# The second norm of an AdaLN attention and MoE layer: modulation moved behind the transpose

### What does this kernel compute?

```python
x = L0_attn_x                                   # (4, 1024, 256), f32
mod = (_silu(L0_c) @ L0_wmod).reshape(4, 6, 1, -1)
sa, ca, ga, sb, cb, gb = (mod[:, i] for i in range(6))
ga, gb = (sign(g) * max(|g|, 0.25) for g in (ga, gb))
h = _layernorm(x, axis=-1) * (1 + ca) + sa
x = x + ga * attention(h)       # 16 heads of 16, 4 sink keys and the last 128; masked where cols > rows + t_ctx - t
h = _layernorm(x, axis=-1) * (1 + cb) + sb      # the second norm
x = x + gb * moe(h)

def moe(x):                                     # 4096 tokens, E = 16 experts, M = 128, top 2
    shared = silu(x @ ws_gate) * (x @ ws_up) @ ws_down
    scores = sigmoid(x @ gate_w.T)
    topk_w, topk_idx = top_k(scores, 2); topk_w = topk_w / topk_w.sum(-1) * 2.5
    routed = sum over the two chosen experts of topk_w * (silu(x @ w_gate[e]) * (x @ w_up[e])) @ w_down[e]
    return routed + shared
```

### What was edited?

ACT now makes the normalised row tile `x_hat` in one activation (scale 1/std, bias -mean/std, the bias computed by DVE in `shifts_of`; tile 7 by DVE in `normalise_last`). PE transposes `x_hat` instead of `h_sb`. ACT's eviction of the transpose is two activations, one for each 128 columns, whose scale and bias are per-partition columns of 1 + cb and sb; those columns come from eight small matmuls more in the setup. The rows for the scatter are made apart: POOL writes `x_hat` times 1 + cb into `h_sb`, and DVE adds sb in place (`shift_row`), for all eight tiles, later than before. The modulation of the attention's own norm for the next batch (`at_modulate`) moves from DVE to ACT, except for the first batch.

```diff
                         in_=h_sb[:, j, :], in_offset=None).then_inc(scattered[j // 2], 16)
 
             def scale(b, j):
-                pool.wait_ge(S["x_centred"], scale_no(b, j) + 1)
-                pool.tensor_tensor(scaled[:, j, :], scaled[:, j, :], mbc(b, CB), ALU.mult).then_inc(S["x_scaled"], 1)
+
+                row = h_sb[:, j, 0:D]
+                if j < TPB - 1:
+                    pool.wait_ge(S["x_hat"], hat_no(b, j) + 1)
+                else:
+                    pool.wait_ge(S["x_hat_last"], b + 1)
+                if b > 0:
+                    pool.wait_ge(scattered[j // 2], b * (2 * 16 * TOPK))
+                pool.tensor_tensor(row, hat(j), mbc(b, CB), ALU.mult).then_inc(S["h_scaled"], 1)
+
+            def scatter_pair(j):
+                scatter(j)
+                scatter(j + 1)
 
             rsqrt(0, 0)
-            pool.wait_ge(S["ld_ws"], 48)
-            pool.wait_ge(S["mod_first"], 16)
-            scale(0, 0)
-            scale(0, 1)
             for b in range(B):
                 rsqrt(b, 1)
-                scale(b, 2)
-                scale(b, 3)
+                if b == 0:
+                    pool.wait_ge(S["ld_ws"], 48)
+                    pool.wait_ge(S["mod_first"], 16)
+                if b == 1:
+                    pool.wait_ge(S["mod_in"], 16 * (B - 1))
+                scale(b, 0)
+                scale(b, 1)
                 if b > 0:
                     pool.wait_ge(S["slots_ready"], b * GPB)
-                    scatter(GROUP)
-                scale(b, 4)
-                if b > 0:
-                    scatter(GROUP + 1)
-
+                    scatter_pair(GROUP)
                     pool.wait_ge(S["y_ps"], b * TPB)
                 pool.tensor_tensor(wsd_gated[:], wsd_sb[:], mbc(b, GB), ALU.mult).then_inc(S["wsd_ready"], 1)
+                scale(b, 2)
                 if b > 0:
-                    scatter(GROUP + 2)
-                scale(b, 5)
-                if b > 0:
-                    scatter(GROUP + 3)
+                    scatter_pair(GROUP + 2)
+                scale(b, 3)
                 if b + 1 < B:
                     last_norm(b + 1)
                 if b == 0:
                     rsqrt(b, 3)
-                scale(b, 6)
+                scale(b, 4)
+                scale(b, 5)
                 pool.wait_ge(S["slots_ready"], b * GPB + 1)
-                scatter(0)
-                scatter(1)
+                scatter_pair(0)
                 if b + 1 < B:
                     rsqrt(b + 1, 0)
                 rsqrt(b, 2)
-                if b + 1 < B:
-                    if b == 0:
-                        pool.wait_ge(S["mod_in"], 16 * (B - 1))
-                    scale(b + 1, 0)
-                    scale(b + 1, 1)
-                scatter(2)
-                scatter(3)
+                scale(b, 6)
+                scatter_pair(2)
+                scale(b, 7)
             for part in range(HALVES - 1, PARTS):
                 pool.wait_ge(S["slots_ready"], part + 1)
                 for i in range(PART):
...
 
             def h_copy(b, j):
                 act.wait_ge(S["tr_ps"], b * TPB + j + 1)
-                copy(ht[:, j % UNROLL, :, :].rearrange("p c n -> p (c n)"), bank[0][:, 0:D]).then_inc(S["tr_sb"], 1)
+                for c in range(C):
+                    last = act.activation(ht[:, j % UNROLL, c, :], bank[0][:, c * P:(c + 1) * P], ACT.Identity,
+                                          scale=mod_col[:, ds((3 * C + c) * B + b, 1)],
+                                          bias=mod_col[:, ds((2 * C + c) * B + b, 1)])
+                last.then_inc(S["tr_sb"], 1)
+
+            def at_modulate(b):
+                act.wait_ge(S["at_xnt"], b + 1)
+                for k in range(C):
+                    act.activation(at_ht[:, k, :], bank[7][:, k * P:(k + 1) * P], ACT.Identity,
+                                   scale=mod_col[:, ds((C + k) * B + b, 1)],
+                                   bias=mod_col[:, ds(k * B + b, 1)]).then_inc(S["at_h"], 1)
 
             def at_exp(b, g):
                 act.wait_ge(S["at_sub"], b * (HG + 1) + g + 1)
                 else:
                     copy(pt_sink[:], bank[PT_BANK[g]][0:H * SINKS, 0:P]).then_inc(S["at_pts"], 1)
 
-            def centre(b, j):
-                act.wait_ge(S["ln_veps"], norm_no(b, norm_of(b, j)))
+            def normalise(b, j):
+                act.wait_ge(S["shift_ready"], shifts.index(f"{norm_of(b, j)}{b}") + 1)
                 if b > 0:
-                    act.wait_ge(S["h_ready"], (b - 1) * TPB + j + 1)
-                act.activation(scaled[:, j, :], xcols(b * TPB + j), ACT.Identity, bias=less_mean[:, j:j + 1])\
-                    .then_inc(S["x_centred"], 1)
+                    act.wait_ge(S["h_scaled"], row_no(b - 1, j) + 1)
+                act.activation(x_hat[:, j, :], xcols(b * TPB + j), ACT.Identity, scale=rstd[:, j:j + 1],
+                               bias=shift[:, j:j + 1]).then_inc(S["x_hat"], 1)
 
             def second_keys(b, heads):
 
             second_keys(0, range(CH))
             own_values(0)
             act.wait_ge(ld_x[0], 16)
-            centre(0, 0)
-            centre(0, 1)
+            normalise(0, 0)
             act.wait_ge(S["setup_ps"], SMALL_GATE)
             copy(sm_ga[:], bank[1][0:NB, 0:D]).then_inc(S["sm_gate_sb"], 1)
             act.wait_ge(S["sm_sub"], 1)
             act.activation(sm_p[:], sm_p[:], ACT.Exp, scale=SCALE).then_inc(S["sm_exp"], 1)
+            act.wait_ge(S["cols_ready"], 2)
+            act.wait_ge(S["mod_out"], 16)
             for b in range(B):
                 if b > 0:
                     tanh(b, 0)
...
                 last.then_inc(S["setup_ps"], 1)
                 if n == 1:
                     at_tr(0)
+            for s in range(2 * C):
+                for k in range(C):
+                    last = mm(bank[3][:, s * B:(s + 1) * B], wmod_sb[:, k, (s + 3 * C) * P:(s + 3 * C + 1) * P],
+                              cond_t[:, k, :], start=(k == 0), stop=(k == C - 1))
+            last.then_inc(S["setup_ps"], 1)
             pe.wait_ge(S["ld_wqk"], 48)
             for k in range(C):
                 transpose(bank[1][:, C * 2 * NB + k * NE:C * 2 * NB + (k + 1) * NE], gate_in[:, k * P:(k + 1) * P])
...
             at_qkv(0)
 
             pe.wait_ge(S["sm_hr"], 3 * C)
+            pe.wait_ge(S["cols_ready"], 2)
             for b in range(B):
                 for k in range(C):
...
 
             def tr(b, j):
 
-                pe.wait_ge(S["h_ready"], b * TPB + j + 1)
+                if j < TPB - 1:
+                    pe.wait_ge(S["x_hat"], hat_no(b, j) + 1)
+                else:
+                    pe.wait_ge(S["x_hat_last"], b + 1)
                 for k in range(C):
-                    last = transpose(bank[0][:, k * P:(k + 1) * P], h_sb[:, j, k * P:(k + 1) * P])
+                    last = transpose(bank[0][:, k * P:(k + 1) * P], hat(j)[:, k * P:(k + 1) * P])
                 last.then_inc(S["tr_ps"], 1)
 
             def gate_up(b, j, first=False):
...
                     gate_up(b, 0, b == 0)
                     at_qkv(b)
                     act_tr(b, 0, b == 0)
+                else:
+                    pe.wait_ge(S["sm_sub"], 1)
                 tr(b, 0)
                 if b > 0:
                     down(b, 0, b == 0)
...
                     v.bn_aggr(mv[:, j, :], st[:, j, :]).then_inc(S["ln_ch"], 1)
                     ln.n += 1
                 dve.wait_ge(S["ln_ch"], ln.n)
-                if n != 2:
-                    v.tensor_scalar(less_mean[:, normed(b, n)], mv[:, normed(b, n), 0], -1.0, None, ALU.mult)\
-                        .then_inc(S["ln_ch"], 1)
-                    ln.n += 1
                 v.tensor_scalar(veps[:, normed(b, n)], mv[:, normed(b, n), 1], EPS, None, ALU.add)\
                     .then_inc(S["ln_veps"], 1)
 
-            def h_tile(b, j, first):
-                dve.wait_ge(S["ln_rstd"], norm_no(b, norm_of(b, j)))
-                if j == TPB - 1:
-                    v.scalar_tensor_tensor(centred[:, 0, :], xcols(b * TPB + j), mv[:, j, 0:1], mbc(b, CB),
-                                           ALU.subtract, ALU.mult).then_inc(S["h_cent"], 1)
-                if not first:
-
-                    dve.wait_ge(scattered[j // 2], b * (2 * 16 * TOPK))
-                if j == TPB - 1:
-                    wait_apart(dve, S["h_cent"], b + 1)
-                else:
-                    dve.wait_ge(S["x_scaled"], scale_no(b, j) + 1)
-                v.scalar_tensor_tensor(h_sb[:, j, 0:D], scaled[:, j, :] if j < TPB - 1 else centred[:, 0, :],
-                                       rstd[:, j:j + 1], mbc(b, SB_), ALU.mult, ALU.add).then_inc(S["h_ready"], 1)
+            def shifts_of(b, n):
+
+                r = normed(b, n)
+                dve.wait_ge(S["ln_rstd"], norm_no(b, n))
+                v.scalar_tensor_tensor(shift[:, r], mv[:, r, 0], -1.0, rstd[:, r], ALU.mult, ALU.mult)\
```

(100 more changed lines are left out.)

### What does the profiler show before the change?

One profiled execution on the slowest core, in us unless ns is written; L12 is line 12 of the kernel. 1 busy time (PEld: TensorE's weight loads), 2 busy tenths in 40 slices (PEclk: granted clock), 3 DMA queues, 4 the chain that ended last, 5 costly groups with the idle time before them and its releaser, 6 DMA issues.

```text
span 333.5 us, 5977 instructions
## 1 busy us (share of the span) xinstructions
PE 270.0 (81%) x1665; PEld 210.7 (63%) x1666; DVE 233.1 (70%) x900; ACT 164.6 (49%) x518; POOL 204.3 (61%) x255
## 2 busy tenths in 40 slices
PE   3997888898988988898975899999999999884000
PEld 3374457665756576665743799899999987773000
DVE  0467568997889878997897655654544787764990
ACT  4142372268335753368124266565655776654540
POOL 6614115847785587738755566556666688775981
PEclk9996999999999999999979599999999999998555
DMA  7939000124626539912266564455557788869693
GB/s 273 341 130 361 26 3 32 65 71 151 191 67 189 147 106 298 257 32 80 81 180 197 187 213 136 155 169 182 161 182 222 230 253 278 259 204 345 236 366 114
DMA packets 41437, 59.78 MB, mean 179 GB/s; under 512 B 5093, under 2 KB 29881, under 8 KB 41405
## 3 DMA queue, kind: packets, MB, share of 16 engines
q1 hardware_dynamic: 34312, 39.91, 40.3%
q0 software_dynamic: 6528, 17.90, 14.9%
q10 hardware_dynamic: 564, 1.59, 1.3%
HBM read 33.57 MB, written 25.80 MB: 178 GB/s over the span
## 4 chain that ended last, share of the span: by engine, by line
PE 52%; DVE 20%; issue 9%; POOL 7%; DMA 5%; ACT 4%; SPq 1%; POOLq 0%; DVEq 0%; ACTq 0%
PE bank L1253 13%; PE bank L914 7%; PE bank L1110 6%; PE bank L1263 6%; POOL ys L664 5%; PE bank L1051 4%; PE bank L1076 3%; DVE bank L1776 2%; PE bank L1130 2%; POOL xs L669 2%; PE bank L928 2%; DMA ys<-pt_win,row_i 2%; DMA ht<-in_L_attn_x_dram 2%; PE bank L957 2%; DVE h_sb L1396 1%
## 5 line engine op out<-in xcount | busy, mean ns | idle before, releaser
L609 POOL DMA_INDIRECT slots<-h_sb,slot_i x64 | 63.9, 999 | 29.6 <-issue 15.3
L1253 PE MATMUL bank<-ht,v_wide 128*128 128x128 f32 x576 | 78.0, 279 | 3.0 <-issue 3.0
L1253 PEld LDWEIGHTS bank<-ht,v_wide 128*128 128x128 f32 x576 | 71.8, 196 | 3.4 <-issue 3.3
L664 POOL DMA_INDIRECT ys<-pt_win,row_i x40 | 38.8, 970 | 25.4 <-ACT pt_win L692 14.9
L692 ACT ACTIVATE ht<-bank 128x256 f32<-128x256 f32 x104 | 39.7, 382 | 18.0 <-PE bank L914 10.4
L1765 DVE TENSOR_TENSOR act_t<-bank,sg 128x128 f32<-128x128 f32 x72 | 20.9, 290 | 38.9 <-ACT sg L861 22.5
L1263 PE MATMUL bank<-w_dn,act_t 128*128 x144 | 44.3, 390 | 0.8 <-issue 0.4
L1110 PE MATMUL bank<-w_route,ht 128*128 128x272 f32 x128 | 38.5, 425 | 6.5 <-ACT ht L692 4.5
L664 POOL DMA_INDIRECT ys<-y_more,row_i x32 | 30.9, 965 | 17.8 <-issue 9.9
L914 PE MATMUL bank<-ident,p_win 128*128 128x128 f32 x198 | 36.1, 278 | 3.4 <-issue 1.6
L914 PEld LDWEIGHTS bank<-ident,p_win 128*128 128x128 f32 x198 | 26.1, 143 | 19.0 <-issue 7.4
(11 more groups left out here) (263 smaller groups left out, 515.8 us busy)
## 6 DMA issues: line engine op xcount, KB each, us to landing
p_win<-slots SPq DMA_DIRECT2D x67, 129.0 KB
slots<-pads SPq DMA_DIRECT2D x28, 129.0 KB
xs<-in_L_attn_x_dram SPq DMA_DIRECT2D x3, 1024.0 KB
wmod_sb<-ys SPq DMA_DIRECT2D x12, 256.0 KB
w_gu<-ys SPq DMA_DIRECT2D x10, 256.0 KB, 2.8
mod_bc<-mod_rows_out SPq DMA_DIRECT2D x4, 512.0 KB, 5.4
w_dn<-in_L_ffn_w_down_dram SPq DMA_DIRECT2D x1, 2048.0 KB
h_sb<-ys SPq DMA_DIRECT2D x8, 256.0 KB
```

The source lines that it names most:

```text
L609: pool.indirect_dma_start(out=slots, out_offset=bass.IndirectOffsetOnAxis(ap=slot_i[:, k, j:j + 1], axis=0), in_=h_sb[:, j, :], in_offset= ...
L664: pool.indirect_dma_start(out=ys, out_offset=bass.IndirectOffsetOnAxis(ap=row_i[:, col:col + 1], axis=0), in_=y_sb[y], in_offset=None).the ...
L1253: last = mm(bank[2 + k % 2][:, half * P:(half + 1) * P], w_now[:, k, c, half * M:(half + 1) * M], ht[:, k, c, :], start=(c == 0), stop=(c ...
```

### What were the times without the change?

| | |
|---|---|
| time, median of 3 | 338.01 us (337.43 to 338.07) |
| the profiled execution | 335.28 us, span 333.5 us |
| mean granted clock of PE | 0.934 of full speed |
| busy, share of the span | PE 81%, PEld 63%, DVE 70%, POOL 61%, ACT 49% |
| chain that ended last | PE 52%, DVE 20%, issue 9%, POOL 7%, DMA 5%, ACT 4% |

### Faster or slower?

Slower: a run takes 4.8% more time than it did.

| | before | changed |
|---|---|---|
| median | 337.46 us (335.47 to 338.07, 10 runs) | 357.18 us (351.42 to 359.3, 9 runs) |
| ratio | | 1.048, 95% interval 1.0434 to 1.0527 |
| profiled execution | 335.28 us, span 333.5 us | 353.48 us, span 351.5 us |

The changed kernel is 4.8% slower, some 16 us. Five of its nine runs, at 357 us and above, had a lower mean granted clock than the rest; the ratio leaves them out, and it puts the kernel near 354 us, where the profiled execution lies. The two profiled executions are 18.2 us apart, 2 us more than the ratio gives.

The account below looks back on a forecast made before the run. In the four batches neither PE nor DVE was taken as full; they hand the path to each other. Terms -3 - 2 + 3, about -2 us, gave 335.8 us, between 330.5 and 340.5, with 0.60 for faster.

Parts of the forecast that it names:

- the worst case in sight: Later eviction delays `gate_up` on nearly every tile, 32 times 0.3, DVE waits for POOL's rows; half the gains: 342 us.
- the term "-2": First two batches: `h_sb` of other tiles leaves its place on the DVE chain, comes later under PE's work; 2 us gained.
- DVE would wait for POOL's rows behind the scatters: Part of the 342 us case: DVE now waits for POOL's scaled rows behind the scatters.
- counted as saved: Batch's end: last tile's `centred` (0.47), `h_sb` (0.75) and `at_ht` (0.64) leave the path, 1.86 us in all.
- The setup matmuls: Setup: eight small matmuls more, costing about as much as the 1 us that tile 0 gains.
- the 1 us that tile 0 saves: Start: tile 0 no longer waits for the broadcast modulation rows, 1 us, offset by the eight setup matmuls.
- The eviction: Two activations replace `h_copy`: 0.25 to 0.4 us later on 32 tiles, showing on a third of them, 3 us.
- The gain at the batches' ends: DVE's 1.86 us in series becomes about 1.0: some 0.9 us for each of three or four ends, 3 us.
- The 2 us forecast for the first two batches: `h_sb` of other tiles on these batches' DVE chain comes later, under PE's work: 2 us more gained.

### Why was the prediction wrong?

The forecast was 335.8 us with 342 as the worst case in sight; the kernel took 1.048 times the time before (1.0434 to 1.0527), near 354 us.

**The main cause was in no term of the sum: POOL and DVE collide.** In the middle of each of the last three batches POOL now makes the scaled rows 3, 4 and 5 back to back (in two of them with a small power between), 2.5 to 3.0 us, exactly when DVE adds the modulation's shift to rows and chooses the experts. Meanwhile DVE's operations with both inputs in SBUF, and its small SBUF copies and casts, are stretched: two additions 2.23 instead of 0.75 us, a cast 0.69 instead of 0.17, a comparison 0.77 instead of 0.29, 2.5 us in all. PE's rank matmuls wait for that, 2.6 us, with half of the attention's value products queued behind them, and in two batches PE then ran those at half clock (3.37 instead of 1.96 us). From the first value product to the projection the four batches lost 10.3 of the 17.6 us by which the last projection comes later. With two of the three products cut to 8 columns, and nothing changed on DVE, PE's pause fell to 0.87 us, that stage gave back 7.3 of its 10.3 us in the trace, and the kernel went from 1.048 to 1.0221 times the time before (1.0143 to 1.0298), 8.7 us; 2.8 us of the gain in the trace lie at the start, where the two kernels are the same.

The Trainium skill, SBUF — State Buffer, section "SBUF: two separate sides", says that a Vector operation with two SBUF inputs or in a two-port mode and a GpSimd operation share one pair of ports, held by one of them for the whole instruction. The trace agrees as to which operations suffer. Of the 32 row additions `h_sb<-h_sb,mod_bc` the six that meet POOL's products take 0.83 to 1.46 us, the other 26 take 0.41 to 0.48; additions with an input in PSUM stay at 0.41, such as this one in the changed kernel, which runs wholly beside a product:

```profile
72.53 0.74 POOL L631 TENSOR_TENSOR h_sb<-centred,mod_bc 128x256 f32<-128x256 f32 x1
72.56 0.41 DVE L1456 TENSOR_TENSOR xs<-xs,bank 128x256 f32<-128x256 f32 x1
```

**The step that failed** is the term "-2": the rows of the other tiles "come later, under PE's work", and so were taken as a gain, at 0.42 us an addition wherever it stands. They and the masks for the rank matmuls share DVE's one queue, and the engine beside it matters too. In place of 2 us gained, the stage from the first value product to the projection, in which three of them a batch now stand, lost 10.3 us. The prediction saw that DVE would wait for POOL's rows behind the scatters, and put it into the worst case. That wait did not come: no idle time stands before DVE's row additions. The cost came as longer operations.

The trace of before already had a sign of it. The last tile's `h_sb` of 0.75 us at 97.62 us, counted as saved, takes 0.48 in the last batch, where POOL makes no product beside it, and POOL's line there is:

```profile
96.50 1.59 POOL L615 TENSOR_TENSOR scaled<-scaled,mod_bc 128x256 f32<-128x256 f32 x2
```

**The rows' place alone is the smaller part.** With the additions moved away from the routing the kernel still took 1.0403 times the time before (1.0354 to 1.0451), and the stage from values to projection gave back 4.6 us, against 7.3 with the products cut short, since the routing's own operations met POOL's burst in their stead (the comparison 1.25 instead of 0.29 us).

**The setup matmuls were underpriced.** The eight small matmuls for the columns of 1 + cb and sb were forecast to cost "about as much" as the 1 us that tile 0 saves. They are 1.88 us in PE's chain, and behind them PE fell to 1.2 GHz at about 19 us, in the midst of the attention's first products (3.60 instead of 1.88 us), instead of at about 27 us. With the eviction put back to one plain copy, leaving these matmuls out brought the first logits from 33.3 to 30.0 us, 3.3 us; the changed kernel's own trace has them at 35.3 us, but other kernels with the same setup at 32.5 to 33.6. The other half, the 1 us saved, is not clear: without the column matmuls the first logits came at 30.0 and 29.8 us against 30.7 before, a difference that single executions don't settle.

**The eviction was priced about right.** Forecast was 0.25 to 0.4 us on each tile and 3 us in the sum. Put into the kernel before, alone, it cost 3.0 us (1.0088, 1.0059 to 1.0117). One activation of a pair takes 463 ns, where the forecast took 404 from a row with a scale and no bias; a pair takes 0.81 us against 0.39, so 0.42 more. The Trainium skill, ScalarE: Activation LUTs, section "What ACT_TABLE_LOAD costs", gives 186 ns and 0.833 ns an element, and 93 ns more for each operand by partition: 479 ns is the estimate for 128 columns with two such operands; the trace has 463.

**The gain at the batches' ends exists, but the eviction uses it up.** Forecast were 3 us. From projection to the next batch's sinks the three ends take 41.1 us before and 41.1 in the changed kernel; in three kernels with the plain eviction they take 38.3 to 39.1, so 2 to 3 us were there to be had. The 2 us forecast for the first two batches do not show in any run.

**What is left.** With the rows moved, POOL's two products short, the plain eviction and no column matmuls the kernel takes 1.0056 (1.0017 to 1.0096) times the time before. So these parts account for all but 0.6%. In the trace the stage from values to projection is still 4.0 us longer than before, while the start and the batches' ends are 0.9 and 2.1 us shorter; this was not taken apart further. Two of the four parts leave work out, so this is no faster kernel that computes the layer.

### What carries over to other kernels?

When work is moved between POOL and DVE, price it by when the two run, not by the rows' medians: look in both timelines for POOL operations on SBUF back to back, and count DVE's additions, products, small copies and casts from SBUF to SBUF under them as standing still, but not those that read PSUM. Then ask which queue PE's next wait hangs on; "later" work ahead of a mask or a statistic in the same queue is on the path. And a pause of PE can cost more than its own length, as can matmuls put into an unbroken stretch: here a fall to half clock followed some of the pauses, and came 7 us earlier in the setup.

### What did the runs show of the hardware?

- DVE's wait can last through several POOL instructions. In the kernel with the plain eviction alone a copy of 128x4 took 1.92 us instead of 0.17, from within a power of 0.59 us on POOL to the end of the two products behind it, 1.39 us:

```profile
92.10 1.92 DVE L1471 COPY h_sb<-token 128x4 f32<-128x4 f32 x1
```

- It shows as a longer operation, with no idle time and no releaser: the group's median for the row additions is 418 ns, only the maximum, 1456 ns, tells. POOL's own products can be longer there too: 0.96 us at 93.25 us against 0.74 at 72.53.
- Not every DVE operation is touched. In the changed kernel `MAX8` and `FIND_INDEX8`, which read SBUF, take 0.17 us beside POOL's products as elsewhere.
- POOL's indirect DMAs, about 0.96 us each, leave DVE's large operations nearly alone: of the changed kernel's row additions, eight ran wholly under one and took 0.41 to 0.42 us. Before, the cast and the comparison at 85.77 and 85.98 us ran beside one at their usual 0.17 and 0.29 us.
- PE's first fall to 0.50 came at about 19 us in the changed kernel, in the midst of unbroken matmuls, and at about 27 us before, when PE had stood still for some 2 us. In the middle of a batch a fall came at pauses of 2.61 and 2.59 us in the changed kernel, of 2.87 us in the kernel with the plain eviction and of 1.92 us in the one that also leaves the column matmuls out. It did not come at pauses of 2.10, 2.80, 1.90, 2.44 and 2.46 us in these same kernels, nor at 1.57 us and less in the others. So the length of the pause alone does not tell whether the clock falls.
